# Second expert stage: three chunks in blocks sorted by expert, the fourth chunk over all experts with an fp32 down step

**Profiler page.** One profiled execution on the slowest core, in us unless ns is written; L12 is line 12 of the kernel. 1 busy time (PEld: TensorE's weight loads), 2 busy tenths in 40 slices (PEclk: granted clock), 3 DMA queues, 4 the chain that ended last, 5 costly groups with the idle time before them and its releaser, 6 DMA issues.

```text
span 816.6 us, 13532 instructions
## 1 busy us (share of the span) xinstructions
PE 778.5 (95%) x4328; PEld 544.7 (67%) x4328; DVE 627.8 (77%) x1600; ACT 525.5 (64%) x1163; POOL 420.0 (51%) x443
## 2 busy tenths in 40 slices
PE   4988899999889999999999999999999999999998
PEld 2666688886556666675666666766656667778886
DVE  7988688789799757779767778667696957877787
ACT  6556566655677767666767757667567755556654
POOL 1053999984334333333433334334335435699973
PEclk9999999999999999999999999999999999999999
DMA  8012454481000000000000000000010061254201
GB/s 231 3 43 27 107 128 97 67 302 77 1 2 1 1 1 2 1 2 1 2 1 1 2 1 1 1 2 0 2 40 14 27 91 44 54 113 92 77 13 53
DMA packets 51157, 35.16 MB, mean 43 GB/s; under 512 B 2656, under 2 KB 48608, under 8 KB 51088
## 3 DMA queue, kind: packets, MB, share of 16 engines
q1 hardware_dynamic: 51088, 34.30, 17.3%
HBM read 33.04 MB, written 1.25 MB: 42 GB/s over the span
## 4 chain that ended last, share of the span: by engine, by line
PE 77%; DVE 11%; ACT 4%; issue 4%; DMA 2%; POOL 2%; SPq 0%; DVEq 0%; POOLq 0%; ACTq 0%
PE psum L1004 14%; PE psum L986 12%; PE psum L971 11%; PE psum L249 10%; PE psum L524 8%; PE psum L250 8%; PE psum L251 8%; PE psum L928 4%; DVE prob L1104 2%; POOL hid_lo L816 2%; ACT x_norm L315 1%; DMA gate_all<-gates 1%; DVE hid L678 1%; DVE hid L658 1%; DVE ln_stats L264 1%
## 5 line engine op out<-in xcount | busy, mean ns | idle before, releaser
L1369 POOL TENSOR_SCALAR prob<-prob,ones 128x512 f32<-128x512 f32 x256 | 173.9, 692 | 272.2 <-DVE ones L1093 272.2
L1272 ACT ACTIVATE prob<-prob,ones 128x512 f32<-128x512 f32 x256 | 183.6, 719 | 124.4 <-DVE ones L1104 124.4
L816 POOL TENSOR_TENSOR hid_lo<-hid,hid_hi 128x512 fp32r<-128x512 f32 x125 | 187.1, 1512 | 73.6 <-ACT hid_hi L598 72.1
L1104 DVE CUSTOM_DVE_ANT_0 prob<-psum,bias_band 128x512 f32<-128x512 f32 x256 | 161.6, 687 | 71.3 <-PE psum L971 70.5
L678 DVE TENSOR_TENSOR hid<-hid,gate_all 128x512 f32<-128x512 f32 x118 | 117.6, 999 | 14.8 <-DMA gate_all<-gates 3.7
L1004 PE MATMUL psum<-probT,v 128*64 128x512 f32 x512 | 124.0, 605 | 0.0
L986 PE MATMUL psum<-ident,prob 128*128 128x128 f32 x1024 | 123.3, 273 | 0.0
L986 PEld LDWEIGHTS psum<-ident,prob 128*128 128x128 f32 x1024 | 114.6, 140 | 10.3 <-issue 2.8
L658 DVE TENSOR_TENSOR hid<-silu,psum 128x512 f32<-128x512 f32 x128 | 87.2, 683 | 43.6 <-PE psum L251 33.9
L591 ACT ACTIVATE silu<-psum 128x512 f32<-128x512 f32 x128 | 76.2, 597 | 65.4 <-PE psum L251 64.8
L598 ACT CAST hid_hi<-hid 128x512 fp32r<-128x512 f32 x128 | 78.5, 618 | 55.7 <-DVE hid L678 52.1
(11 more groups left out here) (165 smaller groups left out, 1204.3 us busy)
## 6 DMA issues: line engine op xcount, KB each, us to landing
gate_all<-gates SPq DMA_DIRECT2D x59, 256.0 KB, 5.4
bias_band<-bias_rows SPq DMA_DIRECT2D x16, 448.0 KB, 9.2
w_raw<-in_w_gate SPq DMA_DIRECT2D x16, 128.0 KB, 2.8
w_raw<-in_w_up SPq DMA_DIRECT2D x16, 128.0 KB, 2.8
w_raw<-in_w_down SPq DMA_DIRECT2D x16, 128.0 KB, 3.5
x_res<-in_x SPq DMA_DIRECT2D x4, 256.0 KB, 6.0
out<-x_res SPq DMA_DIRECT2D x3, 256.0 KB, 2.3
wqT<-in_WqT SPq DMA_DIRECT2D x1, 512.0 KB, 7.6
```

Source lines behind the costliest of these rows:

```text
L816: nc.gpsimd.tensor_tensor(m["hid_lo"][:, s % 2, half, :], m["hid"][:, s % DEEP, half, :], m["hid_hi"][:, s % 2, half, :].bitcast(F32), ALU ...
L1104: nc.vector.tensor_tensor_reduce(out=prob[:, buf, h, :], in0=bank[scores_home(n) + h][:, :], in1=row_bias, scale=-1.0, scalar=NEG_START, o ...
L1272: nc.scalar.activation(prob[:, buf, h, :], prob[:, buf, h, :], ACT.Exp, bias=peak[:, buf, h:h + 1], scale=-1.0, accum_out=total[:, buf, h: ...
L1369: nc.gpsimd.tensor_scalar(prob[:, buf, h, :], prob[:, buf, h, :], inv[:, buf, h:h + 1], 1.0, ALU.mult, ALU.mult).then_inc(a_n, 1)
```

**Timings so far.**

| what | value |
|---|---|
| median of 3 runs | 817.91 us (816.34 to 818.4) |
| the profiled execution's own time | 818.59 us |
| its span in the trace | 816.6 us |
| TensorE (PE) busy | 778.5 us, 95% |
| VectorE (DVE) busy | 627.8 us, 77% |
| ScalarE (ACT) busy | 525.5 us, 64% |
| GpSimd (POOL) busy | 420.0 us, 51% |
| PE's share of the chain that ended last | 77% |
| granted TensorE clock, mean | 0.996 |

**Task.**

```python
def ffn(x, router_w, w_gate, w_up, w_down):     # E = 8 experts, D = 128, H = 256
    xt = x.reshape(-1, D)                       # 2048 tokens
    topk_vals, topk_idx = jax.lax.top_k(xt @ router_w.T, 2)
    g = jax.nn.sigmoid(topk_vals)
    g = g / (g.sum(axis=-1, keepdims=True) + 1e-10)
    out = jnp.zeros_like(xt)
    for e in range(E):
        ge = jnp.sum(jnp.where(topk_idx == e, g, jnp.zeros_like(g)), axis=-1)
        h = jax.nn.silu(xt @ w_gate[e]) * (xt @ w_up[e])
        out = out + ge[:, None] * (h @ w_down[e])
    return out.reshape(B, S, D)

x = x + ssm(layernorm(x))
x = x + ffn(layernorm(x), ...)
x = x + attention(layernorm(x))
x = x + ffn(layernorm(x), ...)
```

**Change tried.** The second expert stage is written anew; the first stays. Chunks 0 and 1 form one group and chunk 2 another. For each group the two choices of each token are counted by expert (a scan on DVE, a matmul with ones on PE), every choice gets a row in a list sorted by expert, padded to blocks of 128 rows (23 and 15 blocks, 38 in all), and GpSimd scatters the normalized token rows to DRAM by index, one DMA for 128 rows. In a block PE reads the block's expert from SBUF into a register and slices the weights, all eight experts of which stand split in SBUF, by that register. The block's output goes back to DRAM in sorted order; GpSimd gathers a token's two rows by index, and VectorE adds them with their gates. Chunk 3 goes over all experts as before, with hidden values and down weights in fp32 and one matmul for each half of the hidden values.

```diff
+        GROUPS = [(0, 2 * QT), (2 * QT, 3 * QT)]
+        N_BLOCKS = [(2 * (n1 - n0) * P - E) // P + E for n0, n1 in GROUPS]
...
+        def scatter_rows(pool, g, n, r):
+            pool.wait_ge(GS["sl"], g + 1)
+            pool.wait_ge(GS["zf"], 16 * len(GROUPS))
...
+            nc.gpsimd.indirect_dma_start(xs_dram[g][:, :], bass.IndirectOffsetOnAxis(
+                GRP[g]["slot"].bitcast(U32)[:, at:at + 1], 0), xn[:, tile, :], None).then_inc(GS["sc"][g], 16)
...
+        def sorted_turn(pe, q):
+            g, b, n = QUADS[q]
+            pe.wait_ge(GS["ld"][g], 16)
+            if q > 0:
+                pe.wait_ge(GS["xl"], q)
+            for j in range(n):
+                last = nc.tensor.transpose(bank[XT_BANK][:, j * P:(j + 1) * P], xs_in[g][:, b + j, :], ident[:, :])
+            last.then_inc(GS["xt"], 1)
...
+        def block_gate_up(pe, i):
...
+            if i >= 3:
+                pe.wait_ge(GS["mul"], i - 2)
+            expert = pe.value_load(GRP[g]["bid"].bitcast(I32)[0:1, b + j:b + j + 1], min_val=0, max_val=E - 1)
+            expert_of[i] = expert
+            w = bass.ds(expert * (2 * FH), 2 * FH)
+            rows = slice(j * P, (j + 1) * P)
+            three(pe, bank[GATE_BANK + i % 3][:, :], xs_hi[:, q % 2, rows], xs_lo[:, q % 2, rows], ws_hi[:, w],
+                  ws_lo[:, w]).then_inc(GS["gu"], 1)
+
+        def block_turn(pe, i):
+            pe.wait_ge(GS["mul"], i + 1)
...
+            for h in range(MT):
+                last = nc.tensor.transpose(bank[HT_BANK + i % 2][:, h * P:(h + 1) * P],
+                                           s_hid[:, i % 3, h * P:(h + 1) * P], ident[:, :])
+            last.then_inc(GS["ht"], 1)
+
+        def block_down(pe, i):
...
+            for h in range(MT):
+                last = nc.tensor.matmul(bank[Y_BANK][:, j * P:(j + 1) * P], hT[:, i % 3, h * P:(h + 1) * P],
+                                        ws_down[:, bass.ds(expert_of[i] * (MT * D) + h * D, D)], start=(h == 0),
+                                        stop=(h == MT - 1))
+            last.then_inc(GS["dn"], 1)
...
+        def block_silu(act, i):
...
+            nc.scalar.activation(s_silu[:, i % 3, :], bank[GATE_BANK + i % 3][:, 0:FH], ACT.Silu).then_inc(GS["sg"], 1)
+        def block_product(dve, i):
...
+            nc.vector.tensor_tensor(s_hid[:, i % 3, :], s_silu[:, i % 3, :], bank[GATE_BANK + i % 3][:, FH:2 * FH],
+                                    ALU.mult).then_inc(GS["mul"], 1)
...
+        def dense_down(pe, e):
...
+            for h in range(MT):
+                pe.wait_ge(MOE[0]["gm"], DONE2 + 2 * e + h + 1)
+                col = slice(e * MT * D + h * D, e * MT * D + (h + 1) * D)
+                last = nc.tensor.matmul(bank[D_BANK][:, :], ws_down[:, col], d_hid[:, e % 2, h, :],
+                                        start=(e == 0 and h == 0), stop=(h == MT - 1), skip_group_check=True)
...
             def leave():                                     # PE
...
+                for i in range(3, ALL_BLOCKS):
+                    q, j = BLOCK[i]
+                    block_gate_up(pe, i)
+                    block_turn(pe, i - 1)
+                    block_down(pe, i - 2)
+                    if j == 1 and q + 1 < len(QUADS):
+                        sorted_turn(pe, q + 1)
...
+                for e in range(1, E):
+                    dense_gate_up(pe, e, 0)
+                    dense_gate_up(pe, e, 1)
+                    dense_down(pe, e - 1)
+                dense_down(pe, E - 1)
+                last_turn(pe)
...
         def at_pool(pool):                                   # in the attention's slots, and behind them
...
-                if HIGH_AT <= n < HIGH_AT + 6:
-                    weight_low(pool, 1, (n - HIGH_AT) // 3, (n - HIGH_AT) % 3)
+                if SCATTER_AT <= n < SCATTER_AT + 4 * QT:
+                    scatter_rows(pool, 0, (n - SCATTER_AT) // 2, (n - SCATTER_AT) % 2)
+                if LOW_AT <= n < LOW_AT + E:
+                    split_low(pool, n - LOW_AT)
+            for n in range(QT):
+                for r in range(2):
+                    if n + r > 0:
+                        pool.wait_ge(GS["gu"], 4 * n + 2 * r)
+                    scatter_rows(pool, 1, n, r)
+            done = 0
+            for g in range(len(GROUPS)):
+                for n in range(tiles_of(g)):
+                    for r in range(2):
+                        if done < 2 * QT:
+                            pool.wait_ge(GS["gu"], min(FIRST_BLOCK[1] + 4 + done, ALL_BLOCKS))
+                        else:
+                            pool.wait_ge(MOE[0]["g"], DONE2 + done - 2 * QT + 1)
+                        gather_rows(pool, g, n, r)
+                        done += 1
```

More of the change, by code:

```diff
@@ new lines, in build, with carve @@
+        ys_in = [place(at, f"y_rows{g}", [P, 2, n1 - n0, D]) for g, (at, (n0, n1)) in
+                 enumerate(zip((R(0), R(8)), GROUPS))]
+        over = lambda at, name: place(at, name, [P, BANK])
+        first_half = [over(XH_AT, "over_hi0"), over(XL_AT, "over_lo0")]
+        second_half = [over(XH_AT + BANK, "over_hi1"), over(XL_AT + BANK, "over_lo1")]
+        def carve(homes, wide, sizes):
+            at, out = [0] * len(homes), {}
+            for name, size in sizes:
+                i = min(i for i in range(len(homes)) if at[i] + size <= wide)
+                out[name] = homes[i][:, at[i]:at[i] + size]
+                at[i] += size
+            return out
@@ new lines, in build @@
+        shared = carve(second_half, BANK, SHARED + group_sizes(1))
+        DENSE = [("logits", QT * E), ("top", QT * E), ("topi", QT * E), ("pick", 2 * QT * E), ("gates", QT * E),
+                 ("gatesT", P), ("topf", 2 * QT), ("gw", 2 * QT), ("gsum", QT)]
+        GRP = [carve(first_half, BANK, group_sizes(0)), shared, carve([dense_route], 4 * KB, DENSE)]
+        d_gates_dram = nc.dram_tensor("dense_gates_rows", (QT, E, P), F32, kind="Internal").ap()
+        xs_dram = [nc.dram_tensor(f"xs_{g}", (nb * P, D), F32, kind="Internal").ap() for g, nb in enumerate(N_BLOCKS)]
@@ L512, in down @@
             w_hi, w_lo = weights_of(k, e)
[L513 to L517, removed]
+            pe.wait_ge(q["hl"], 2 * s + 2)
             if s == FIRST[k][e]:
@@ L542, in experts_tensor @@
         def experts_tensor(pe, k, turn_in):
-            for s in range(8 + k, END + 4):
+            for s in range(8, END + 4):
                 expert_step(pe, k, s)
@@ L555, in experts_tensor @@
             down(pe, k, END + 6)
[L557 to L582, removed]
         def silu_of(act, k, s, half):
@@ L717, in experts_vector @@
                 vector_step(dve, k, END + 5)
[L718 to L733, removed]
+                vector_step(dve, k, END + 6)
             add_sums(dve, k, 1)
@@ L823, in experts_pool @@
                     weight_low(pool, k, e, piece)
-                if k == 1 and s == STEPS_K - 2:
-                    return
                 low_of(pool, k, s, 1)
+        QUADS = [(g, b, min(4, nb - b)) for g, nb in enumerate(N_BLOCKS) for b in range(0, nb, 4)]
+        BLOCK = [(q, j) for q, (g, b, n) in enumerate(QUADS) for j in range(n)]
+        QUAD_END = [FIRST_BLOCK[g] + b + n for g, b, n in QUADS]
+        QUADS_TO = [max(q for q, quad in enumerate(QUADS) if quad[0] == g) + 1 for g in range(len(GROUPS))]
@@ new lines, in build, with tiles_of, by_tile, by_choice @@
+        GATE_BANK, HT_BANK, XT_BANK, Y_BANK = 1, 4, 0, 6
+        assert len(BLOCK) == ALL_BLOCKS
+        def tiles_of(g):
+            return GROUPS[g][1] - GROUPS[g][0] if g < len(GROUPS) else QT
+        def by_tile(g, name, last=E):
+            return GRP[g][name].rearrange("p (n e) -> p n e", e=last)
+        def by_choice(g, name):
+            return GRP[g][name].rearrange("p (r n) -> p r n", r=2)
+        def by_expert(g, name):
+            return GRP[g][name].rearrange("p (e n) -> p e n", e=E)
@@ new lines, in build, with group_link, group_shared @@
+        g_done = [0]
+        def group_link(dve, ins):
+            g_done[0] += 1
+            ins.then_inc(GS["rt"], 1)
+            dve.wait_ge(GS["rt"], g_done[0])
+        def group_shared(dve):
+            dve.wait_ge(GS["lg"], 1)
+            one = iota8[:, 1:2]
+            nc.vector.tensor_tensor_scan(shared["upto"], one.to_broadcast([P, P]), ident[:, :], 0.0, ALU.mult, ALU.add)
+            for n in (2 * QT, QT):
+                nc.vector.memset(shared[f"again{n}"], 1.0)
+            group_link(dve, nc.vector.tensor_tensor_scan(shared["count"], one.to_broadcast([P, N_BLOCKS[0]]),
+                                                         one.to_broadcast([P, N_BLOCKS[0]]), -1.0, ALU.mult, ALU.add))
+            for n in (2 * QT, QT):
+                last = nc.vector.memset(shared[f"again{n}"].rearrange("p (e n) -> p e n", e=E)[:, :, 0:1], 0.0)
+            group_link(dve, last)
@@ new lines, in group_logits @@
+        def group_logits(pe, g, home):
```

(178 more changed lines are left out.)

486 lines of the change are left out of this document (311 added, 175 removed).

**Estimate beforehand.** The prediction took TensorE to bound the second expert stage, matmul to matmul. Its terms, -100 - 11 + 76 - 3 + 4 + 2 = -32 us, gave 786 us, with a range of 764 to 814.

**Outcome.** The kernel now needs 2.7% less time.

| what | before | after |
|---|---|---|
| median | 817.61 us | 795.24 us (794.64 to 796.53, 4 runs) |
| ratio after to before, over all runs | | 0.9732, 95% interval 0.9718 to 0.9746 |
| the profiled execution's own time | 818.59 us | 796.53 us |
| its span | 816.6 us | 794.5 us |
| first matmul of the second expert stage | 659.95 us | 669.88 us |

A forecast was written before the change was run, and what follows sets the result against it.

The forecast's parts named there:

- 24 steps taken out: Second expert stage, chunks 0 to 2: removing 24 steps of 4.17 us, all on the path, saves 100 us.
- wait for the broadcast gates: Second expert stage: the 10.9 us wait goes, since chunk 3's gates have the whole block stage to arrive; -11 us.
- 38 blocks: Blocks replacing the steps of chunks 0 to 2: 1.25 us matmul work plus 0.75 us allowance, 2.0 us each, 76 us.
- chunk 3: Last chunk, still over all experts: falls from 4.17 to about 3.7 us an expert, 3 us saved.
- handing over from attention: Attention, full on TensorE: sorting on VectorE and scatters on GpSimd may cost it 4 us.
- the end: End of the kernel: the last gather and its adds lengthen it by 2 us.
- price of an fp32 matmul: Down matmuls: 0.11 us each in blocks, 0.45 us for 512 columns in chunk 3, from projection and value matmul rows.
- allowance of 0.75 us: Every block: TensorE's read of the expert number into a register and address arithmetic, priced by no row, 0.75 us.
- the 1.8 us at which the change would have lost time: Blocks, opposing case: uncovered register read of about 1.8 us, 3 us a block, kernel about 824 us; chance of slower 0.14.
- Roughly hides: Blocks: loop from gate/up over silu and product to transpose, near 1.1 us, roughly hides with one other block between.

**Why the prediction was right in its direction and time, and where its steps missed.**

The prediction was 786 us with a range of 764 to 814; the kernel took 795.24 us. The main cause is the one that it named: in the second expert stage TensorE computes 38 blocks of one expert each in place of 24 steps over all experts, and the 24 steps of 4.17 us (100 us) were replaced by about 72 us. That the fp32 down step is not the cause is shown by putting it alone into the kernel before: 822.44 us against 818.68, slower. Term by term, from the two traces:

| term | predicted | measured | how measured |
|---|---|---|---|
| 24 steps taken out | -100 us | -100 us | 24 x 4.17 |
| wait for the broadcast gates; measured: all stalls of the stage | -11 us | -7 us | 152.5 us from the stage's first matmul to its last before, less 145.7 us of matmuls (133.4 in the steps, 12.3 of attention, norm, router and transposes) |
| 38 blocks | +76 us | +72 us | 82.8 us from the first block to chunk 3, less 10.6 us of value and projection matmuls, norm and router |
| chunk 3 | -3 us | +2.6 us | 8 x (4.49 - 4.17) |
| handing over from attention | +4 us | +10 us | first matmul 9.9 us later, 1.9 us of it work that stood behind it before; 2.1 us more for value matmuls at the lower clock |
| the end | +2 us | +1 us | last down matmul to the end 5.1 us, before 4.15 |
| transposes of chunk sums | not named | -1.3 us | three fewer, 0.44 us each |
| sum | -32 us | -22.7 us | the spans differ by 22.1 us |

The steps that failed:

- The steps taken out lay on the path, but the 10.9 us of the gates' wait did not. It is VectorE that waits there. The busy time by stretch of the kernel before has TensorE at work without a gap during the wait (second row), and almost throughout the 50 us around it:

```profile
700.00:750.00 50.00, 48.01 (x208) 37.95 (x208) 38.91 (x65) 31.49 (x59) 41.40 (x31) 1.00 0.44 90
712.60:723.60 11.00, 11.00 (x49) 8.90 (x48) 7.63 (x10) 6.48 (x12) 10.37 (x8) 1.00 0.64 122
```

The wait reaches TensorE only at its end, through GpSimd's low part of the hidden values, as 0.69 us of idle time at 729.27 us. The trace lists 3.3 us of waits in the whole stage, for VectorE and GpSimd; the rest of the 7 us is in gaps too short to be listed. That the stalls came near the 11 is luck.

- The price of an fp32 matmul was read as half of what it is. For 128 columns it came from the output projection, 32 pieces in 3.57 us, but these are records, and an fp32 matmul has two: they are 16 matmuls, and a down matmul takes 0.22 us, not 0.11. For 512 columns the row was of another shape: 16 records in 3.58 us are 8 value matmuls of 64 output columns, 0.45 us each, while a down matmul of 128 output columns took 0.86 us (four records, so two matmuls, in 1.72 us). So chunk 3, forecast at 3.7 us an expert, takes 4.49, and loses 2.6 us where 3 were to be gained.
- The blocks, at 2.0 us forecast, came to 1.9, but by other parts. The allowance of 0.75 us for reading the expert's number into a register was too large: with the experts fixed at build time the kernel took 786.34 us, 8.9 us less, or 0.23 us a block, and far from the 1.8 us at which the change would have lost time. The down matmuls were 0.22 us dearer a block, and 6.0 us (0.16 a block) came from what was not foreseen at all: the exponential of chunk 3's gates between the blocks' Silus makes ScalarE load two tables of 1.28 us each, TensorE stands idle, and its granted clock then falls (0.81 over 18 us). With Silu in that place, the exponential left out, the kernel took 789.28 us with the clock at 1.00. The Trainium skill says in "ScalarE activation tables: per-element evaluation and per-set limits", section "What a function is on this engine", that two functions of different sets are one load of 1283 ns apart. The trace agrees: both loads took 1.28 us. The kernel paid about 6.0 us for the two, since the idle time and the lower clock came on top. That three errors nearly cancelled and left a block close to its forecast is luck.
- "Roughly hides", said of the loop over silu and product, was half right. With one of a block's two down matmuls left out, 8.5 us of matmul time, the kernel took 792.11 us, only 3.1 us less. TensorE's waits in the blocks grew from 7.9 to 11.0 us, and one block more ran at the lower clock. That the loop with the register read in it is nearly as long as the matmuls fits this, but no run shows it alone.
- The hand-over from attention took 6 us more than forecast. The prediction looked at how busy VectorE was, not at the order in the queues: the split of the first sorted rows stood behind the last copies of the attention, and TensorE idled for 1.9 and 3.05 us and went on at the lower clock (0.68 over the next 12 us). The profiled execution was a little unlucky there: the two kernels with one down matmul left out and with Silu in place of the exponential have the same code at this place, started the blocks 1.7 and 2.1 us earlier and had 0.87 and 0.86. With the split moved ahead of those copies and two routing pieces of VectorE moved into the blocks the kernel took 788.34 us, 6.9 us less.

With the register read, the exponential and the late split taken out together the kernel took 776.47 us, 18.8 us less than with them: so much the three cost the sorted form. How the 6.9 us divide between the earlier split and the two moved routing pieces was not tried.

**What to carry to other kernels.**

When a stage is cut by giving the bounding engine less to do, read the price of each new operation from records per operation of the program, not from records alone, and look at what sits at the seams: the first hand-over into the new stage, a table change inside it, a register read behind a wait. A wait in the chain is worth what the bounding engine idles in it, which the busy time of that stretch tells. Idle stretches of TensorE of 3.05 us and of 1.65 and 1.91 us were here followed by matmuls at the lower clock that cost 2.1 and 2.5 us again (value matmuls of 5.74 us where another run had 3.65; two blocks of 2.6 and 3.1 us where others take 1.4 and 1.8), so count a stall on its path higher than its length.

**What the runs showed of the hardware that was not expected.**

A cast of 8 columns on VectorE took 3.92 us in the changed kernel, where its twin of 16 columns took 174 ns. The timeline of both engines:

```profile
637.49 3.92 DVE L893 CAST over_hi<-over_hi 128x8 f32<-128x8 uint32 x1
637.52 1.30 POOL L989 TENSOR_TENSOR ws_lo<-ws_raw,ws_hi 128x512 fp32r<-128x512 f32 x1
638.78 1.36 POOL L1789 TENSOR_SCALAR prob<-prob,ones 128x512 f32<-128x512 f32 x2
...
640.12 1.26 POOL L989 TENSOR_TENSOR ws_lo<-ws_raw,ws_hi 128x512 fp32r<-128x512 f32 x1
```

It ended when GpSimd's unbroken run of four operations ended (640.12 + 1.26 = 641.38 us), and the five other runs of the sorted form show the same 3.92 to 3.95 us. The Trainium skill, "SBUF — State Buffer", section "Who interferes with whom", says that a cast on VectorE can take a port pair that it shares with GpSimd, and that the loser is then fully blocked. The trace agrees in that the cast stood until GpSimd was done, with one thing beside it: the cast waited through four GpSimd operations in a row, not one. No run here moved the cast alone, so what it costs the kernel stays open.

Something alike lies closer to TensorE's path. The last step of chunk 2's gate weights, also on 8 columns, took 0.98 us beside a GpSimd operation and ended with it:

```profile
662.54 1.26 POOL L989 TENSOR_TENSOR ws_lo<-ws_raw,ws_hi 128x512 fp32r<-128x512 f32 x1
...
662.85 0.98 DVE L962 TENSOR_TENSOR over_lo<-over_lo 128x8 f32<-128x8 f32 x1
```

The same line took 0.17 us for chunk 3 (at 709.28 us, with GpSimd idle). Behind the slow one in VectorE's queue stood the copy for which TensorE waited 1.87 us before the first block. No run changed this step alone.
